# Turning a layer's state by DMA transposes instead of TensorE transposes, in an eight-core Fourier layer tower

### Which function is being tuned?

```python
def spectral_conv(x, w1, w2):
    x_ft = jnp.fft.rfft2(x)
    out_ft = jnp.zeros((b, w1.shape[1], h, w // 2 + 1), dtype=x_ft.dtype)
    out_ft = out_ft.at[:, :, :M1, :M2].set(jnp.einsum('bixy,ioxy->boxy', x_ft[:, :, :M1, :M2], w1))
    out_ft = out_ft.at[:, :, -M1:, :M2].set(jnp.einsum('bixy,ioxy->boxy', x_ft[:, :, -M1:, :M2], w2))
    return jnp.fft.irfft2(out_ft, s=(h, w))
h = layer_norm(x @ fc0_w + fc0_b, ln0_g, ln0_b)
for i in range(LAYERS):                       # 4
    x1 = spectral_conv(h, w1, w2)
    x2 = jnp.einsum('bchw,oc->bohw', h, conv_w[i]) + conv_b[i][None, :, None, None]
    h = layer_norm(x1 + x2, ln_g[i], ln_b[i])  # over the channels
    if i < LAYERS - 1:
        h = gelu(h)
```

### Which lines change?

The SP queue transposes the state from SBUF to SBUF, two DMAs of 128 x 1024 float16 (256 KB) for each two chunks, eight a slot. TensorE's `turn` and the two evictions `turn_high` and `turn_low` go. The w order that the evictions permuted stays as it comes, and the rows of `fwd_w` are permuted on the host to match. The four products `forward_y` move: the first from the middle of step 0 to its end, the second from the end of step 0 to the middle of step 1; the third and fourth stay, as do their evictions' places but for the same shift.

```diff
-        "fwd_w": np.kron(two, fw),
+        "fwd_w": np.kron(two, fw).reshape(2, WJ, WQ, 4 * KY).transpose(1, 0, 2, 3).reshape(128, 4 * KY),
...
-    TURN_AT = {4: 0, 5: 1, 6: 2}
+    TURN_AT = {3: 0, 4: 1, 6: 2, 7: 3}
+    FORWARD_Y_AT, FORWARD_Y_MID = {0: 0, 1: 2, 2: 3}, {1: 1}
+    SPEC_LOW_EARLY, SPEC_LOW_LATE = {1: 0, 2: 2, 3: 3}, {1: 1}
...
+        def turn(g, f):
+
+            sp.wait_ge(s["h_ready"], NCH * g + 2 * f + 2)
+            if g > 0:
+
+                sp.wait_ge(s["fy_done"], A_FILLS * g)
+            for e in range(2):
+                at = e * QCOLS + f * TURN
+                sp.dma_start(rows16[:, at:at + TURN].rearrange("p (b r) -> p b r", r=128),
+                             hidden[g % nq][:, at:at + TURN], transpose=True).then_inc(s["rows_in"], 16)
...
+                if t in TURN_AT and has_forward(g):
+                    turn(g, TURN_AT[t])
                 if t == TOKENS_AT and g > FORWARD + 1:
...
-        def turn(g, f):
-
-            if (g, f) == (0, 0):
-                pe.wait_ge(s["late_in"], n_loads["late_in"])
-            pe.wait_ge(s["h_ready"], 8 * g + 2 * f + 2)
...
         def forward_y(g, f):
 
             if f == 0:
-                pe.wait_ge(s["turn_dve"], T_FILLS * (g + 1))
-                pe.wait_ge(s["turn_act"], T_FILLS * (g + 1))
-            if f >= 2:
+                if g == 0:
+                    pe.wait_ge(s["late_in"], n_loads["late_in"])
+                pe.wait_ge(s["rows_in"], 16 * 2 * T_FILLS * (g + 1))
+            if A_FILLS * g + f >= 2:
                 pe.wait_ge(s["fy_taken"], A_FILLS * g + f - 1)
-            rv = rows16.rearrange("p (e a w c) -> p e a w c", e=2, a=2, w=SIDE)
+            rv = rows16.rearrange("p (e w c) -> p e w c", e=2, w=128)
...
-                if t == 0 and has_forward(g - 1):
-                    forward_y(g - 1, 0)
+                if t in FORWARD_Y_MID and has_forward(g - 1):
+                    forward_y(g - 1, FORWARD_Y_MID[t])
...
-                if t + 1 < A_FILLS and has_forward(g - 1):
-                    forward_y(g - 1, t + 1)
+                if t in FORWARD_Y_AT and has_forward(g - 1):
+                    forward_y(g - 1, FORWARD_Y_AT[t])
...
-                if t in TURN_AT and has_forward(g):
-                    turn(g, TURN_AT[t])
...
-            if has_forward(g):
-                turn(g, T_FILLS - 1)
...
-        def turn_high(g, f):
...
-        def turn_low(g, f):
```

More of the change, by code:

```diff
@@ L38 @@
 D_FILLS, A_FILLS, B_FILLS, T_FILLS = 4, 4, 2, 4
+TURN = QCOLS // T_FILLS
 W_SCALE = 64.0
@@ L91, in constants @@
         out[name] = split16(c[name])
-    out["ident16"] = c["ident"].astype(np.float16)
     return {k: np.ascontiguousarray(v) for k, v in out.items()}
@@ L119, in token_tower @@
     ident = sb("ident", [128, 128], F32)
-    ident16 = sb("ident16", [128, 128], F16)
     center = sb("center", [128, 128], F32)
@@ L225, in token_tower @@
              "var_read rstd_step rstd_ready rstd_stored cls_stored normed gelu_done "
-             "h_high h_ready turned_high turned_low turn_dve turn_act fy_done fy_high fy_taken "
+             "h_high h_ready rows_in fy_done fy_high fy_taken "
              "fw_done fw_taken mix_done mix_act bias_ps "
@@ L243, in token_tower @@
                          (gain[:], "gain"), (shift[:], "shift")],
-             "late_in": [(ident16[:], "ident16"), (fwd_y[:], "fwd_y"), (fwd_w[:], "fwd_w"), (to_real[:], "to_real"),
+             "late_in": [(fwd_y[:], "fwd_y"), (fwd_w[:], "fwd_w"), (to_real[:], "to_real"),
                          (to_imag[:], "to_imag"), (inv_w[:], "inv_w"), (inv_y[:], "inv_y")]
@@ L252, in half_view @@
         return half_inv[g % 2][:].rearrange("p (h x e j) -> p h e x j", h=2, x=WQ * 4, e=8)[:, part, 2 * f:2 * f + 2]
-    def rows_view(part, f):
-        return rows16.rearrange("p (h a w c) -> p h w a c", h=2, a=2, w=WJ)[:, part, 4 * f:4 * f + 4]
     def spec_y_view(part, f):
@@ L516, in conv_modes @@
             mm.then_inc(s["conv_done"], 1)
-        def turn(g, f):
-            if (g, f) == (0, 0):
-                pe.wait_ge(s["late_in"], n_loads["late_in"])
-            pe.wait_ge(s["h_ready"], 8 * g + 2 * f + 2)
[L523 to L534, removed]
         def forward_y(g, f):
             if f == 0:
-                pe.wait_ge(s["turn_dve"], T_FILLS * (g + 1))
-                pe.wait_ge(s["turn_act"], T_FILLS * (g + 1))
-            if f >= 2:
+                if g == 0:
+                    pe.wait_ge(s["late_in"], n_loads["late_in"])
+                pe.wait_ge(s["rows_in"], 16 * 2 * T_FILLS * (g + 1))
+            if A_FILLS * g + f >= 2:
                 pe.wait_ge(s["fy_taken"], A_FILLS * g + f - 1)
-            rv = rows16.rearrange("p (e a w c) -> p e a w c", e=2, a=2, w=SIDE)
+            rv = rows16.rearrange("p (e w c) -> p e w c", e=2, w=128)
             for j in range(8):
                 mm = product(turn_ps[f % 2][:, j * 2 * SK:(j + 1) * 2 * SK],
-                             lambda e: rv[:, e, :, :, 8 * f + j],
+                             lambda e: rv[:, e, :, 8 * f + j],
                              lambda e: fwd_y[:, e * 2 * SK:(e + 1) * 2 * SK])
@@ L827, in act_program @@
                     square(g + 1, t + 1)
[L828 to L831, removed]
+                if has_forward(g - 1):
+                    if t in FORWARD_Y_MID:
+                        spec_y_high(g - 1, FORWARD_Y_MID[t])
+                    if t in FORWARD_Y_AT:
+                        spec_y_high(g - 1, FORWARD_Y_AT[t])
                 if t in TAKE_MIX_AT and has_forward(g - 2) and not has_last_modes(g - 2):
@@ L836, in act_program @@
                     take_variants(g - 1, VARY_AT[t])
-                if t in TURN_AT and has_forward(g):
-                    turn_high(g, TURN_AT[t])
                 if t == INVERSE_AT and has_inverse(g + 2) and g > FORWARD:
@@ L844, in act_program @@
                     head(g - FORWARD - 1, pairs_at(t))
-            if has_forward(g):
-                turn_high(g, T_FILLS - 1)
             if has_forward(g - 1) and has_last_modes(g - 1):
@@ L1074, in dve_program @@
                 root_ops(g, t, 0, 2)
-                if 1 <= t < A_FILLS and has_forward(g - 1):
-                    spec_y_low(g - 1, t)
+                if t in SPEC_LOW_EARLY and has_forward(g - 1):
+                    spec_y_low(g - 1, SPEC_LOW_EARLY[t])
                 if t == HALF_NCH - 1 and following:
@@ L1080, in dve_program @@
                     deviation(g + 1, t + 1)
-                if t == 0 and has_forward(g - 1):
-                    spec_y_low(g - 1, 0)
+                if t in SPEC_LOW_LATE and has_forward(g - 1):
+                    spec_y_low(g - 1, SPEC_LOW_LATE[t])
                 root_ops(g, t, 2, 4)
@@ L1087, in dve_program @@
                     take_variants(g - 1, VARY_AT[t])
-                if t in TURN_AT and has_forward(g):
-                    turn_low(g, TURN_AT[t])
                 root_ops(g, t, 4, 6)
@@ L1102, in dve_program @@
                     head(g - FORWARD - 1, pairs_at(t))
-            if has_forward(g):
-                turn_low(g, T_FILLS - 1)
             if g + 2 < SLOTS:
```

### What did one profiled run look like?

The page is one execution under the profiler, slowest core; times in us unless marked ns, Lnnn a source line. Parts: engine busy times, 40 slices in busy tenths (PEclk is TensorE's granted clock), DMA queues, the critical chain, the costliest instruction groups (busy, mean ns, idle before and its releaser), DMA issues.

```text
span 1422.7 us, 34045 instructions; the slowest of 8 cores (1411.0 to 1422.7 us)
## 1 busy us (share of the span) xinstructions
PE 1039.9 (73%) x14169; PEld 670.5 (47%) x14169; DVE 1004.4 (71%) x1816; ACT 684.8 (48%) x1118; POOL 574.4 (40%) x497
## 2 busy tenths in 40 slices
PE   5387878887788777877888675666657639394848
PEld 2255656666666666756677422222111115353734
DVE  4877678666876678667776689788888836636455
ACT  1356655565556565556556454454545332152211
POOL 2742456223563235443322276365766533031001
PEclk9958989989999899989999877777565655555557
DMA  6243222332222432223232441122221020000000
GB/s 149 57 121 89 57 82 57 92 103 82 66 74 70 124 79 61 56 66 79 67 81 56 113 108 48 41 80 75 72 52 25 1 57 1 0 1 1 0 0 8
DMA packets 81245, 87.31 MB, mean 61 GB/s; under 512 B 48498, under 2 KB 49826, under 8 KB 81092
## 3 DMA queue, kind: packets, MB, share of 16 engines
q1 hardware_dynamic: 81092, 85.14, 22.8%
HBM read 61.64 MB, written 10.89 MB: 51 GB/s over the span
## 4 chain that ended last, share of the span: by engine, by line
PE 35%; DVE 34%; issue 10%; ACT 10%; DMA 5%; POOL 3%; SPq 2%; DVEq 0%; ACTq 0%
PE bank L213 15%; DVE mix_w L958 4%; DVE dev L906 4%; DVE dev L898 3%; PE bank L587 3%; DMA scale<-rstd_dram 3%; DVE newton L877 3%; DVE spec L931 3%; DVE newton L879 2%; PE bank L532 2%; PE bank L1386 2%; ACT dev L746 2%; PE bank L475 2%; DVE rows L951 2%; ACT squares L735 2%
## 5 line engine op out<-in xcount | busy, mean ns | idle before, releaser
L1163 POOL TENSOR_TENSOR hidden<-dev,hidden 128x512 f16<-128x512 f32 x160 | 189.1, 1182 | 471.1 <-ACT hidden L750 471.1
L746 ACT ACTIVATE dev<-dev,shift,gain 128x512 f32<-128x512 f32 x160 | 130.5, 816 | 243.1 <-DVE dev L906 242.1
L898 DVE TENSOR_SCALAR dev<-bank,bias 128x512 f32<-128x512 f32 x160 | 119.5, 747 | 85.0 <-PE bank L213 84.1
L735 ACT ACTIVATE squares<-dev 128x512 f32<-128x512 f32 x160 | 101.0, 631 | 157.6 <-DVE dev L898 156.2
L906 DVE TENSOR_TENSOR dev<-dev,scale 128x512 f32<-128x512 f32 x160 | 144.5, 903 | 15.1 <-DMA scale<-rstd_dram 14.5
L213 PE MATMUL bank<-inv_y,half_inv 104*128 104x256 f16 x768 | 120.8, 297 | 13.2 <-DVE half_inv L888 13.2
L213 PE MATMUL bank<-hidden,conv_w 128*128 128x512 f16 x384 | 122.5, 434 | 0.9 <-DVE dev L898 0.8
L213 PE MATMUL bank<-fwd_y,rows 128*128 128x52 f16 x1536 | 104.9, 222 | 0.1
L213 PEld LDWEIGHTS bank<-fwd_y,rows 128*128 128x128 f16 x1536 | 101.9, 168 | 6.4 <-issue 3.1
L750 ACT ACTIVATE hidden<-dev 128x512 f16<-128x512 f32 x160 | 101.1, 632 | 5.1
L213 PEld LDWEIGHTS bank<-inv_y,half_inv 104*128 104x128 f16 x768 | 86.1, 149 | 35.4 <-DVE half_inv L888 20.5
(11 more groups left out here) (282 smaller groups left out, 2128.6 us busy)
## 6 DMA issues: line engine op xcount, KB each, us to landing
scale<-rstd_dram SPq DMA_DIRECT2D x160, 256.0 KB, 3.8
mix_w<-in_mix_w SPq DMA_DIRECT2D x16, 624.0 KB, 7.4
mix_w<-hidden SPq DMA_DIRECT2D x132, 64.0 KB, 2.0
rstd_dram<-rstd SPq DMA_DIRECT2D x160, 32.0 KB
spec_dram<-stage SPq DMA_DIRECT2D x32, 156.0 KB, 3.4
mixed_in<-spec_dram SPq DMA_DIRECT2D x16, 312.0 KB, 3.5
variants<-hidden SPq DMA_DIRECT2D x60, 64.0 KB, 2.0
hidden<-in_x SPq DMA_DIRECT2D x4, 192.0 KB, 2.7
```

The costliest lines, as they stand in the source:

```text
L735: act.activation(squares[:, (t % SQ) * CHUNK:(t % SQ + 1) * CHUNK], dev_chunk(g, t), ACT.Square).then_inc(s["square_ready"], 1)
L746: act.activation(chunk, chunk, ACT.Gelu if 1 <= P < LAYERS else ACT.Identity, bias=shift[:, P:P + 1], scale=gain[:, P:P + 1]).then_inc(s[" ...
L898: dve.tensor_scalar(dev_chunk(g, t), conv_bank(g, t)[:], 1 / W_SCALE, bias[:, P:P + 1], ALU.mult, ALU.add).then_inc(s["dev_ready"], 1)
L1163: pool.tensor_tensor(state[:, QCOLS + t * CHUNK:QCOLS + (t + 1) * CHUNK], dev_chunk(g, t), state[:, t * CHUNK:(t + 1) * CHUNK], ALU.subtra ...
```

### How long did it take before?

| | before |
|---|---|
| median of 3 runs | 1422.17 us (1421.25 to 1427.08) |
| profiled execution: time, span of the slowest core | 1424.47 us, 1422.7 us |
| PE / DVE / ACT / POOL busy, share of the span | 73% / 71% / 48% / 40% |
| stretch of one slot, 466 to 511 us: PE, DVE, ACT, POOL busy | 38.90, 32.12, 26.44, 11.81 us |
| the same stretch: granted clock, DMA share, GB/s | 0.89, 0.41, 111 |
| DMA queue q1, whole span | 81092 packets, 85.14 MB, 22.8% of 16 engines |

### What was expected?

TensorE, VectorE and ScalarE were taken to set the end of each 46 us forward slot in turns. From 1422 us, 40 gained by removing the turn and 22 added by waiting gave 1404 us, range 1360 to 1500.

### Did it help?

Change in run time: +1.6%.

| | before | after |
|---|---|---|
| median | 1422.76 us (1421.25 to 1427.08, 4 runs) | 1446.39 us (1444.39 to 1447.16, 4 runs) |
| profiled execution: time, span of the slowest core | 1424.47, 1422.7 us | 1446.51, 1444.7 us |

The ratio is 1.0159 with a 95% interval of 1.0134 to 1.0183: the kernel got slower by about 24 us. The runs of before are the three of the table further up and one more.

What follows compares the result with a forecast made beforehand.

Steps and rivals of the forecast that it cites:

- The turn on TensorE and its evictions stand on the path: Forward slots: two transpose sets and two evictions, together 4.87 us a slot, set the slot's end; removing them gains about 40 us.
- a cap of 78: Most that removing TensorE's transposes and both evictions could gain over 16 forward slots, in us; half was counted.
- A 256 KB transpose lands in 4 to 5.6 us, and a pair in 6 to 8: SP queue, forward slots: landing times in us, taken from a plain load and a store, with a pair partly overlapping.
- The store that the 5.6 us were scaled from: A 156 KB store, taken as runs of 208 bytes landing in 3.4 us, scaled to 5.6 us for 256 KB.
- TensorE waits 1 to 3 us a slot for the last pair: Forward slots: the last pair starts only at the state's last chunk; 16 to 48 us in the worse half, likely 22.
- The sum: Forward slots: a pair's 6 to 8 us set against the room before the first product, giving 1 to 3 us waiting.
- The room: Time for the last pair: from the old turn, 441.00, to the second product's place, 446.94, less some 2 us.
- The slots: All 16 forward slots were given the same wait of 1 to 3 us for the last pair.
- The later products are only an order of the work: Transform over y: the first product now stands about where the second stood, 446.94; no cost was put on this.
- The strongest way to slower: Forward slots: last pair takes 11 us, TensorE waits 6 us a slot, about 1470 us; slower had chance 0.39.
- The `scale` part: SP queue, forward slots: scale loads queue behind the pairs of transposes; part of the case for about 1470 us.

### Why the prediction of a gain was wrong

Predicted were 1404 us, a gain of 18; measured were 1446 us, a loss of 24. The main cause of the slowdown is TensorE waiting for the turned state. In the changed kernel the first product of each slot's transform over y waits for the slot's last pair of DMA transposes, 55.9 us in sixteen slots on the slowest core (48 to 61 us over the eight cores). Across the runs the time follows this wait almost one for one:

| what ran | wait of TensorE for the turned state, us | median, us | median less wait |
|---|---|---|---|
| transposes in the first slot only, later slots reuse them | 0 | 1386.6 | 1387 |
| last pair reads columns ready earlier, weight loads spread over two slots | 20.8 | 1409.9 | 1389 |
| last pair reads columns ready earlier | 32.8 | 1418.3 | 1386 |
| products half a step to a step later | 46.1 | 1437.9 | 1392 |
| weight loads spread over two slots | 50.6 | 1436.6 | 1386 |
| the change as it is | 55.9 | 1446.4 | 1390 |

The two rows with spread weight loads come from a chip on which the kernel before took 1425 us, the others from chips on which it took 1422 to 1423. Core by core it holds too: over the eight cores of these six runs the wait goes from 0 to 61 us, and the span less the wait stays between 1374 and 1394 us.

The prediction's steps, one by one:

- *The turn on TensorE and its evictions stand on the path; removing them gives about 40 us of a cap of 78.* The mechanism was right and the size came near. With the turned state never waited for, the kernel took 1387 us against 1422 before: 35 us, although the later place of the products, put alone into the kernel before, cost about 9 us. That half of the cap would be gained was a guess.
- *A 256 KB transpose lands in 4 to 5.6 us, and a pair in 6 to 8.* This was somewhat too slow. One landed in 3.8 us (median), and the last pair of an ordinary slot was there 5.1 us after the state was ready. (The store that the 5.6 us were scaled from has runs of 104 float32, 416 bytes, in the kernel, not 208.)
- *TensorE waits 1 to 3 us a slot for the last pair, likely 22 us in all.* This is the step that failed: the wait was foreseen, but it was 55.9 us. Three things mis-sized it.
  - The sum. The prediction took 5.9 us from the old turn to the second product, less some 2 us of removed work. That leaves 3.9 us of room, and a pair of 6 to 8 us would come 2 to 4 us too late, 33 to 65 us in sixteen slots. The 1 to 3 us need a room of 5 us, and the likely 22 us mean 1.4 us a slot; by its own numbers the forecast would have been near 1422 - 40 + 49, an estimate of 1431 us and no gain.
  - The room, which was smaller still: 2.8 us in an ordinary slot (state ready at 452.83, TensorE out of work at 455.67). The old turn, 1.07 us, and the first product, 1.59 us, had both stood in that distance, and TensorE, no longer stopped by the turn, had run 0.76 us ahead when the state was ready. The pair's 5.1 us came 2.35 us too late there, and twelve ordinary slots waited 1.8 to 3.3 us, 29.7 us together. That this lies about in the 1 to 3 us is luck: the pair was taken too slow and the room too large.
  - The slots, which were taken to be all alike. In three slots the SP queue also loads the next layer's weights, one 624 KB load right ahead of the last pair; these waited 21.9 us. Spreading these loads over two slots cut those three waits to 10.7 us and the kernel to 1437 us. The first slot's 4.3 us make up the rest.
- *The later products are only an order of the work.* The prediction gave the move no price. Alone, in the kernel before, it cost about 9 us (ratio 1.0063); why is not shown.
- *The strongest way to slower: the last pair takes 11 us, TensorE waits 6 us a slot, and `scale` loads queue behind the pairs, about 1470 us.* The direction came true, and through the same wait, but at 3.5 us a slot and not because the transposes were slow. The `scale` part hardly did: normalization waited 23.8 us for these loads, 14.5 us before, and 19.0 us with almost no transposes. The rows before and after the change:

```profile
DVE dev L906 <- DMA scale<-rstd_dram: 14.5, 8, 3.9
```

```profile
DVE dev L884 <- DMA scale<-rstd_dram: 23.8, 15, 4.6
```

General load on the queue and the DMA engines is not the main cause. With all 128 transposes still issued but the last pair early and the weight loads spread, the kernel took 1410 us, 23 us above the one that turns once, and TensorE waits 20.8 us of that for the turned state. So little is left for a cost of the transposes outside that wait. The load may well lengthen the wait itself: neither the late last chunk nor the weight loads right ahead of the pair explain these 20.8 us, and what does is open.

Taken together: 1422 - 35 + 56 = 1443 us, against 1446 measured.

### What carries over to other kernels?

When work moves from an engine to a DMA, look first at the transfer that starts last; here it set the price. Compare its time from ready source to landing with the work that the consumer really has left in that stretch, after the change, instruction by instruction, and carry the difference into the sum as it comes out. Count as removed everything that now stands behind the wait, the first consumer included. Then look for the slots in which the same queue carries something large just ahead of it; an average slot hides them.

### What did the runs show of the hardware?

The SP queue is held by a transpose longer than by a plain load: 1.30 us (median; 1.23 to 4.19 us) to issue one of 256 KB, against 0.57 us for the 256 KB load of `scale`. The rows give the shortest, median and longest issue in ns.

```profile
L376 SPq DMA_TRANSPOSE rows<-hidden x128: 1233/1304/4191, 56.9 to 785.9; - x128
```

```profile
L350 SPq DMA_DIRECT2D scale<-rstd_dram x160: 514/565/1232, 32.1 to 1058.2; - x160
```

The changed kernel has 135,016 more packets for 33.4 MB more, 247 bytes each. They also kept the DMA engines busy for longer: the queue took 22.8% of the 16 engines' span for 85.1 MB before and 36.3% for 118.7 MB after, so each added byte took an estimated 1.6 times the engine time of an average byte before.

Landing times of the two are alike, 3.8 and 3.6 us. The Trainium skill, "Advanced Engine Details and Errata", section "X-Bar Transpose (TRN2)", says that transposing DMAs are as fast as regular ones; by landing time this trace agrees, by the time to issue and the engines' time for a byte it does not. The Trainium skill, "VectorE: DVE Perf Modes", section "The three transpose paths", gives 1309 ns for a 128 x 128 block of bf16 by DMA; eight blocks at that rate would be an estimated 10.5 us, and here eight blocks landed in 3.8 us.

TensorE gave back part of the removed work in clock. The 1024 transposes that went had been busy for 80.1 us, but TensorE's busy time fell by only 41.6 us. A stretch of about twelve forward slots before, after, and with transposes in the first slot only (start and end, length, busy time and instructions of PE, of its weight loads, of DVE, ACT and POOL, granted clock, DMA share, GB/s):

```profile
120.00:672.00 552.00, 451.23 (x8766) 352.32 (x8759) 400.78 (x766) 316.38 (x516) 230.82 (x204) 0.92 0.29 77
```

```profile
123.00:699.00 576.00, 428.33 (x8112) 318.52 (x8112) 393.01 (x718) 269.76 (x469) 231.14 (x204) 0.85 0.55 118
```

```profile
120.00:641.00 521.00, 413.01 (x7931) 310.81 (x7932) 387.44 (x707) 265.85 (x462) 230.50 (x203) 0.89 0.30 81
```

The mean granted clock fell from 0.92 to 0.85 with the waits and to 0.89 without them, so more of the stretch ran at the lower of the clock's two levels (1.2 against 2.4 GHz). All eight cores show it: 0.91 to 0.93, 0.84 to 0.86 and 0.89 to 0.91. Over the whole kernel a convolution product's mean time rose from 434 to 460 ns. What the clock alone cost in time was not measured: the waits and the lower clock came together.
